# A GNN layer on eight cores: the LayerNorm's root on ScalarE, the message bias on VectorE, and two changes of order

## The chip, the cores and the metric

The kernel runs on one Trainium2 chip, on all 8 of its NeuronCores; every core takes 4 of the 32 batches and the cores do not exchange data. The metric is the device time of the slowest core in microseconds (us). PE is TensorE's matmul, PEld its weight load, DVE VectorE, ACT ScalarE, POOL GpSimd, SP SyncE.

## The reference

The input x is 32 batches of 256 nodes with 128 features. What is computed, cut to its core:

```python
h = maximum((x - mean(x)) / sqrt(var(x) + 1e-5), 0)           # over the 128 features
# the layer on h:
c = relu(bn1(conv1(hT)))                                      # 1x1 convolution over channels
x_conv = relu(bn2(conv2(c, 17 taps)) + hT)                    # 17 taps along the nodes
s = h @ w_se.T + b_se                                         # 3 numbers for each node
A = exp(-(|s_n|^2 + |s_m|^2 - 2 s_n.s_m)) * adj
x_nmp = A @ relu(h @ w_msg.T + b_msg)                         # messages
gi = [x_conv, x_nmp] @ w_ih.T + b_ih;  gh = h @ w_hh.T + b_hh # 3 gates of 128 each
r, z = sigmoid(gi_r + gh_r), sigmoid(gi_z + gh_z)
out = x + (1 - z) * tanh(gi_n + r * gh_n) + z * h
```

## The kernel before, in words

Each core holds 1024 tokens (4 batches of 256), as 8 tiles of 128 tokens or as two halves of 512 columns. Each engine has its instruction list written out by hand, and the lists meet only in semaphores; what the source says is the order on the engine. Every engine works strictly down its list, so an instruction that waits holds back everything after it.

PE's list, in stages: warm-up matmuls on a tile of ones (`warm`, L600, 17 of them before the first transposition); transposition of the normalised tiles of half 0 (`transpose_x`, L604); two matmuls that lay the message bias into PSUM (`message_bias`, L618); `conv1(0)`; the transpositions of half 1; the messages' matmuls (`messages`, L622), `conv1(1)`, the space points, the other messages; then plain 32-bit matmuls with sums of taps (L697 to L705, recorded at L597), of which the first needs `dif0` and `s01_done`; then split matmuls (high and low parts, recorded at L592): h's part of the candidate gate (`hidden_n`), the filters `a`, the distances (L649), the filters `b`, the aggregation (L657), and last the gates R (reset), N (candidate) and Z (update), L749 to L765. A gate is a sum of three parts, of h (`HID`), of the convolution (`CON`) and of the aggregate (`AGG`), each of three matmuls with 512 columns (256 for a piece of Z).

The LayerNorm: DVE takes statistics (L355) and moments (L361), adds epsilon (`var_eps`, L365) and negates the mean (L366); POOL raises `var_eps` to -0.5 (L216); DVE normalises tiles 0, 1 and 4, 5, 6 in one instruction each (`norm_apply`, L368), and ACT tiles 2, 3 and 7 in two each (`centre` L235, `scaled` L238). ACT then takes each transposed half out of PSUM with a Relu (`h_evac`, L242): this is h. DVE splits h into `h_hi` and `h_lo` (L372, L376), computes the scale and bias of the batch norms by a chain of six small instructions (L456 to L463), the sums of taps (`tap_sum`, L384) and the differences of shifted columns (`dif0`, L474, and so on). ACT takes the messages out of PSUM with a Relu (`messages_evac`, L259), the bias already being in them, and computes the exponentials (`affinity`, L251) in place; DVE multiplies these with the mask (L387), after both `base_sum` (L518).

At the end DVE and ACT follow the gates: `reset_tanh`, `reset`, `candidate` (waits for `in_mm`, the candidate gate's matmuls), `cand_tanh`, `change`, and for four pieces `update_tanh`, `kept`, `update`, output.

Of the kernel before, what the change touches and what calls it, by code (L numbers as in the profile page):

```python
# [4 lines left out]
P = 128  # L5
# [27 lines left out]
WARM_UP, WARM_STATS, WARM_VAR, WARM_RSTD = 13, 1, 1, 2  # L33
# [15 lines left out]
def gnn_layer(nc, x_tok, x_chan, mask_t, first, bias_rows, w2, wg, out):  # L49
# [3 lines left out]
    with ctx:  # L53
# [3 lines left out]
        def sem(name):  # L57
# [5 lines left out]

        brow, brow_hi, brow_low_row = sb("brow", [P, P]), sb("brow_hi", [P, P], f32r), sb("brow_low_row", [P, P])
        brow_parts, ones_r = sb("brow_parts", [P, P], f32r), sb("ones_r", [P, P], f32r)
# [7 lines left out]
        minus_half = sb("minus_half", [P, TILES])  # L73
# [6 lines left out]
        var_eps, rstd = sb("var_eps", [P, TILES, 1]), sb("rstd", [P, TILES, 1])  # L80
# [32 lines left out]
        pool_chain, ident_set, half_set, ones_set, ones_r_set, pad_set = (  # L113
            sem(n) for n in ("pool_chain", "ident_set", "half_set", "ones_set", "ones_r_set", "pad_set"))
# [3 lines left out]
        st_done, mom_done, var_done, mean_done, rstd_done, xn_done, ctr_done, xa_done = (  # L118
            sem(n) for n in ("st_done", "mom_done", "var_done", "mean_done", "rstd_done", "xn_done", "ctr_done", "xa_done"))
# [21 lines left out]
        rh_done, brow_zero, brow_hi_done, brow_low_done, bias_set, e_done, nk_done, y_done = (  # L141
            sem(n) for n in ("rh_done", "brow_zero", "brow_hi_done", "brow_low_done", "bias_set", "e_done", "nk_done",
                             "y_done"))
# [40 lines left out]
        def _(sp):  # L184
# [5 lines left out]
            sp.dma_start(wg_raw[:], wg).then_inc(s_wg, 16)  # L190
            sp.wait_ge(s_w2, 16)
# [9 lines left out]
        def _(pool):  # L201
# [9 lines left out]
            minus_half1 = minus_half[:].unsqueeze(2)  # L211
# [6 lines left out]
            pool.tensor_tensor(scale_c[:], tmp_c[:], minus_half[:, 0:2], ALU.pow).then_inc(scale_pow, 1)  # L218
# [9 lines left out]
        def _(act):  # L228
# [3 lines left out]
            act.wait_ge(brow_zero, 1)  # L232
            act.dma_start(brow[0:2], bias_rows).then_inc(s_row, 16)
# [53 lines left out]
            act.wait_ge(mean_done, 1)  # L287
            centre(2)
            centre(3)
            act.wait_ge(rstd_done, 1)  # L290
            scaled(2, 1)
            scaled(3, 2)
            act.wait_ge(mean_done, 2)
            centre(7)
            h_evac(0)
            act.wait_ge(rstd_done, 2)
            scaled(7, 3)
            h_evac(1)
# [52 lines left out]
        def _(dve):  # L351
# [6 lines left out]
            def norm_moments(k):  # L358
                dve.wait_ge(st_done, 2 * k + 2)
                for t in range(HALF_TILES * k, HALF_TILES * (k + 1)):  # L360
                    last = dve.bn_aggr(moments[:, t], stats[:, t])  # L361
                last.then_inc(mom_done, 1)
                dve.wait_ge(mom_done, k + 1)
                at = half_tiles(k)
                dve.tensor_scalar(var_eps[:, at], moments[:, at, 1:2], EPS, None, ALU.add).then_inc(var_done, 1)  # L365
                dve.tensor_scalar(minus_mean[:, at], moments[:, at, 0:1], -1.0, None, ALU.mult).then_inc(mean_done, 1)  # L366

# [46 lines left out]
            def update(q):  # L414
# [6 lines left out]
            dve.memset(brow[:], 0.0).then_inc(brow_zero, 1)  # L421
# [7 lines left out]
            dve.wait_ge(ones_set, 1)  # L429
            dve.tensor_copy(ones_r[:], ones[:]).then_inc(ones_r_set, 1)  # L430
# [4 lines left out]
            norm_stats(2)  # L435
            norm_stats(3)
            norm_moments(1)
            dve.wait_ge(rstd_done, 1)
            norm_apply(0)
            norm_apply(1)  # L440
            dve.wait_ge(s_row, 16)
            dve.tensor_copy(brow_hi[:], brow[:]).then_inc(brow_hi_done, 1)
            dve.wait_ge(brow_hi_done, 1)
            dve.tensor_scalar(brow_low_row[:], brow_hi[:].bitcast(f32), ident[:, 1:2], None, ALU.mult)\
                .then_inc(brow_low_done, 1)
            dve.wait_ge(brow_low_done, 1)
            dve.tensor_tensor(brow_parts[:], brow[:], brow_low_row[:], ALU.subtract).then_inc(bias_set, 1)
# [4 lines left out]
            dve.wait_ge(rstd_done, 2)  # L452
            for t in (4, 5, 6):
                norm_apply(t)
            dve.wait_ge(scale_pow, 1)
# [9 lines left out]
            h_hi_part(0)  # L465
            h_lo_part(0)
            h_hi_part(1)

# [3 lines left out]
            dve.wait_ge(pad_set, 1)  # L472
            dve.wait_ge(c1_act, 1)
            dve.tensor_tensor(dif0[:], shifted(c1[:, 0], UC), twice(c1[:, 1, :, 0:UC]), ALU.subtract).then_inc(d0_done, 1)  # L474
# [9 lines left out]
            h_lo_part(1)  # L484
# [64 lines left out]
            def residual(k):  # L549
# [35 lines left out]
        def _(pe):  # L585
# [18 lines left out]
            def transpose_x(k, by_act):  # L604
                for q in range(HALF_TILES):
                    t = HALF_TILES * k + q
                    if q < HALF_TILES - by_act:
                        pe.wait_ge(xn_done, (0, 2)[k] + q + 1)
                    else:
                        pe.wait_ge(xa_done, (0, 2)[k] + q - (HALF_TILES - by_act) + 1)  # L610
# [7 lines left out]
            def message_bias(q):  # L618
                pe.matmul(message_lot(q), ones_r[:], brow_parts[:].unsqueeze(1).to_broadcast([P, HALF_TILES, P]),  # L619
                          start=True, stop=False)  # L620

            def messages(q, j):  # L622
                o = message_lot(q)
                for i in range(j, HALF_TILES, MT):
                    b = (HALF_TILES * q + i) // MT
                    last = pe.matmul(o[:, i], h[:, j * HALF + b * P:j * HALF + (b + 1) * P], wm_sb, start=False,  # L626
                                     stop=i == HALF_TILES - 1)
# [30 lines left out]
            def aggregate(b):  # L658
                pe.wait_ge(aff_done, b + 1)
# [16 lines left out]
            pe.wait_ge(var_done, 1)  # L676
            warm(WARM_VAR)
            pe.wait_ge(rstd_done, 1)
            warm(WARM_RSTD)
            pe.wait_ge(ident_set, 1)  # L680
            transpose_x(0, 2)
            pe.wait_ge(ones_r_set, 1)
            pe.wait_ge(bias_set, 1)
            for q in range(2):
                message_bias(q)
            pe.wait_ge(s_first, 16)
            conv1(0)
            transpose_x(1, 1)
# [126 lines left out]
```

## Time and profile before

| | us |
|---|---|
| median of 2 runs (53.08 and 53.53) | 53.31 |
| the profiled execution's own time | 52.99 |
| its span on core 2, the slowest | 50.9 |
| spans of the other cores | 50.3 to 50.6 |
| PE busy in the span | 45.9 (90%) |
| DVE busy | 40.7 (80%) |
| ACT busy | 25.2 (50%) |
| POOL busy | 4.7 (9%) |

All times below are of core 2 and count from the start of its span, unless another core is named. Instructions of one engine overlap a little in the records: an instruction's row shows its start and its own duration, while the next in a full queue starts up to 0.1 us before that is over. A 32-bit matmul is recorded as two passes, so 17 warm-up matmuls are x34.

### The profile page before, as it was taken

The numbers are of one execution on the slowest core, as the hardware profiler recorded it, in microseconds if no ns is written. First come the engines' busy times: TensorE is split into PE (matmuls) and PEld (weight loads), VectorE is DVE, ScalarE is ACT, GpSimd is POOL, SyncE is SP. The second block draws the span as 40 slices with busy tenths as digits, with TensorE's granted clock in tenths as the row PEclk, the third lists the DMA queues.
The fourth block names the chain that finished last, engine by engine and source line by source line (L and its number), as shares of the span: only waits on it lengthen the run. The fifth ranks groups of instructions, "written<-read, shape, count | busy, mean of one in ns | idle before, by whom it ended". The sixth has DMA issues, their size and how long they took to land.

```text
span 50.9 us, 802 instructions; the slowest of 8 cores (50.3 to 50.9 us)
## 1 busy us (share of the span) xinstructions
PE 45.9 (90%) x282; PEld 40.1 (79%) x282; DVE 40.7 (80%) x100; ACT 25.2 (50%) x45; POOL 4.7 (9%) x14
## 2 busy tenths in 40 slices
PE   1999999999999999999999999999999999999000
PEld 1999995492888888899987999988887878998000
DVE  3239699979999999999999799999592494899810
ACT  0271664265999994899101940435405505753300
POOL 4400757700000000000000000000000000000000
PEclk9999999999999999999999999999999999999999
DMA  0497999844899630000000000000000000001441
GB/s 0 134 304 94 236 301 323 268 203 89 277 354 274 154 119 6 0 0 0 0 0 0 0 0 0 13 0 0 0 0 0 0 0 0 0 0 64 142 154 52
DMA packets 1879, 4.53 MB, mean 89 GB/s; under 512 B 210, under 2 KB 1364, under 8 KB 1620
## 3 DMA queue, kind: packets, MB, share of 16 engines
q1 hardware_dynamic: 1584, 4.23, 29.5%
q10 hardware_dynamic: 292, 0.26, 1.8%
q8 instruction: 2, 0.03, 0.3%
q14 instruction: 1, 0.01, 0.0%
HBM read 3.97 MB, written 0.52 MB: 88 GB/s over the span
## 4 chain that ended last, share of the span: by engine, by line
PE 90%; DVE 2%; ACT 1%; issue 1%; DVEq 0%
PE bank L592 44%; PE bank L597 19%; PE bank L602 13%; PE bank L616 4%; PE bank L626 4%; PE bank L653 2%; PE bank L611 2%; PE bank L619 1%; PE bank L635 1%; ACT tz L284 1%; DVE cand L412 1%; DVE final L418 1%; DVE ones L420 0%; DVEq L417 0%
## 5 line engine op out<-in xcount | busy, mean ns | idle before, releaser
L602 PE MATMUL bank<-ones 128*128 128x128 f32 x34 | 6.8, 393 | 1.0 <-DVE ones L420 1.0
L602 PEld LDWEIGHTS bank<-ones 128*128 128x128 f32 x34 | 6.6, 304 | 1.0 <-DVE ones L420 1.0
L592 PE MATMUL bank<-xa_hi,wa_hi 128*128 128x256 f32 x14 | 4.0, 285 | 0.0
L592 PE MATMUL bank<-xa_lo,wa_hi 128*128 128x256 f32 x14 | 4.0, 285 | 0.0
L592 PE MATMUL bank<-xa_hi,wa_lo 128*128 128x256 f32 x14 | 4.0, 284 | 0.0
L597 PE MATMUL bank<-dif,w_sum 128*128 128x256 f32 x16 | 3.8, 379 | 0.0
L253 ACT ACTIVATE bank<-bank 128x512 f32<-128x512 f32 x4 | 2.1, 588 | 3.4 <-PE bank L653 3.4
L597 PE MATMUL bank<-mask,msg 128*128 128x256 f32 x16 | 3.6, 379 | 0.0
L592 PE MATMUL bank<-xb_hi,wb_hi 128*128 128x256 f32 x12 | 3.5, 294 | 0.0
L592 PE MATMUL bank<-xb_hi,wb_lo 128*128 128x256 f32 x12 | 3.4, 286 | 0.0
L592 PE MATMUL bank<-xb_lo,wb_hi 128*128 128x256 f32 x12 | 3.4, 286 | 0.0
L355 DVE BATCH_NORM_STATS2 stats<-xt 128x6 f32<-128x128 f32 x8 | 1.8, 283 | 1.9 <-DMA xt<-x_tok 1.9
L597 PEld LDWEIGHTS bank<-dif,w_sum 128*128 128x128 f32 x16 | 2.9, 189 | 0.4
L597 PEld LDWEIGHTS bank<-mask,msg 128*128 128x128 f32 x16 | 3.0, 190 | 0.4
L592 PE MATMUL bank<-h_hi,wg_hi 128*128 128x512 f32 (+1 forms) x8 | 3.1, 386 | 0.0
L257 ACT ACTIVATE xc_hi<-xc 128x512 fp32r<-128x512 f32 x2 | 1.3, 631 | 3.5 <-DVE xc L535 3.5
L274 ACT ACTIVATE tr<-bank,bias_c 128x512 f32<-128x512 f32 x2 | 1.4, 690 | 2.9 <-PE bank L592 2.9
L395 DVE SCALAR_TENSOR_TENSOR tr<-tr,ghn 128x512 f32<-128x512 f32 x2 | 1.4, 692 | 1.7 <-ACT tr L274 1.7
L389 DVE TENSOR_TENSOR mask<-bank,mask 128x512 f32<-128x512 f32 x4 | 2.5, 683 | 0.3 <-ACT bank L253 0.3
L592 PE MATMUL bank<-h_lo,wg_hi 128*128 128x512 f32 (+1 forms) x8 | 2.7, 340 | 0.0
L592 PE MATMUL bank<-xc_hi,wg_lo 128*128 128x512 f32 (+1 forms) x8 | 2.7, 340 | 0.0
L592 PE MATMUL bank<-h_hi,wg_lo 128*128 128x512 f32 (+1 forms) x8 | 2.7, 339 | 0.0
(127 smaller groups left out, 126.4 us busy)
## 6 DMA issues: line engine op xcount, KB each, us to landing
w_raw<-w SPq DMA_DIRECT2D x1, 1088.0 KB, 9.0
mask<-mask_t SPq DMA_DIRECT2D x1, 1024.0 KB, 7.4
wg_raw<-wg SPq DMA_DIRECT2D x1, 576.0 KB, 9.9
res<-x_chan SPq DMA_DIRECT2D x1, 512.0 KB, 8.4
out<-final SPq DMA_DIRECT2D x4, 128.0 KB, 1.9
xt<-x_tok ACTq DMA_DIRECT2D x2, 128.0 KB, 3.7
xt<-x_tok SPq DMA_DIRECT2D x2, 128.0 KB, 3.1
first_sb<-first SPq DMA_DIRECT2D x1, 160.0 KB, 4.8
```

The source lines that it names most:

```text
L253: act.activation(bank[B_DIST[b]][:], bank[B_DIST[b]][:], ACT.Exp).then_inc(exp_done, 1)
L257: act.activation(xc_hi[:, halves(2 - c)], xc[:, halves(2 - c)], ACT.Relu).then_inc(xch_done, 1)
L274: act.activation(tr[:, halves(1 - c)], bank[B_R[c]][:], ACT.Tanh, bias=bias_c[:, 2:3], scale=0.5)\
L355: last = dve.bn_stats(stats[:, t], xt[:, t])
L389: dve.tensor_tensor(mask[:, b], bank[B_DIST[b]][:], mask[:, b], ALU.mult).then_inc(aff_done, 1)
L395: dve.scalar_tensor_tensor(tr[:, at], tr[:, at], 1.0, ghn[:, at], ALU.add, ALU.mult).then_inc(rg_done, 1)
L592: last = pe.matmul(out_, w, x, start=first and q == 0, stop=last_ and q == len(pairs) - 1)
L597: last = pe.matmul(out_, w, x, start=q == 0, stop=q == len(terms) - 1)
L602: pe.matmul(bank[B_WARM][:, 0:P], ones[:], ones[:], start=True, stop=True)
L611: last = pe.transpose(bank[B_TRANS[k]][:, q * P:(q + 1) * P], xt[:, t], ident[:])
L616: pe.matmul(bank[B_CONV1[k]][:], w1_sb, h[:, halves(k)], start=True, stop=True).then_inc(c1_mm, 1)
L626: last = pe.matmul(o[:, i], h[:, j * HALF + b * P:j * HALF + (b + 1) * P], wm_sb, start=False, stop=i == HALF_TILES - 1)
```

## The change

1. LayerNorm. `var_eps` and POOL's two powers go. ACT computes `std` = Sqrt(var + eps), 128x4 at a time (`deviation`), and DVE `rstd` = 1/`std` (`norm_scale`). DVE normalises three tiles of each half (0, 1, 2 and 4, 5, 6), ACT one (3 and 7). DVE takes half 1's last statistics and its moments only after normalising half 0.
2. Warm-up: 9 + 1 + 2 matmuls ahead of the transpositions and 1 behind those of half 0, in place of 13 + 1 + 1 + 2.
3. Message bias. The two bias matmuls, the five DVE instructions and the small DMA that prepared them go. A DMA on SP brings the bias as 128 equal rows (64 KB). ACT takes the messages out of PSUM with a Copy; behind `p_sum` DVE adds the bias (two instructions of 128x512), and ACT applies the Relu (two of 128x512), ahead of the exponentials. The aggregation waits for the Relu.
4. Order on DVE: `h_hi` and `h_lo` of half 0 ahead of the batch norm chain, `h_lo` of half 1 and `dif0` ahead of the sums of taps; `base_sum(2)` behind the mask's products.
5. Order on PE at the gates: h's parts of both halves of R first, then CON of both, then h's parts of the first two pieces of Z, then AGG of both halves of R, then N and the rest of Z.

```diff
-WARM_UP, WARM_STATS, WARM_VAR, WARM_RSTD = 13, 1, 1, 2
+WARM_UP, WARM_STATS, WARM_MOMENTS, WARM_H = 9, 1, 2, 1
...
+            sp.dma_start(bias_m[:], bias_rows).then_inc(s_row, 16)
...
-            for k in range(2):
-                at = half_tiles(k)
-                pool.wait_ge(var_done, k + 1)
-                pool.tensor_tensor(rstd[:, at], var_eps[:, at], minus_half1[:, at], ALU.pow).then_inc(rstd_done, 1)
...
-            act.wait_ge(brow_zero, 1)
-            act.dma_start(brow[0:2], bias_rows).then_inc(s_row, 16)
+
+            def deviation(k):
+                act.wait_ge(mom_done, k + 1)
+                act.activation(std[:, half_tiles(k)], moments[:, half_tiles(k), 1:2], ACT.Sqrt, bias=eps[:])\
+                    .then_inc(std_done, 1)
...
-                act.activation(msg[:, half_tiles(q)], message_lot(q), ACT.Relu).then_inc(ms_act, 1)
+                act.activation(msg[:, half_tiles(q)], message_lot(q), ACT.Copy).then_inc(ms_act, 1)
...
+            act.wait_ge(eps_set, 1)
+            for k in range(2):
+                deviation(k)
+                act.wait_ge(mean_done, k + 1)
+                centre(HALF_TILES * k + 3)
+                act.wait_ge(rstd_done, k + 1)
+                scaled(HALF_TILES * k + 3, k + 1)
+                h_evac(k)
...
+            for q in range(2):
+                act.wait_ge(mb_done, q + 1)
+                act.activation(msg[:, half_tiles(q)], msg[:, half_tiles(q)], ACT.Relu).then_inc(relu_done, 1)
             for b in range(CORE_B):
                 affinity(b)
...
+            def norm_scale(k):
+                dve.wait_ge(std_done, k + 1)
+                dve.reciprocal(rstd[:, half_tiles(k)], std[:, half_tiles(k)]).then_inc(rstd_done, 1)
+                dve.wait_ge(rstd_done, k + 1)
...
             norm_moments(0)
             norm_stats(2)
+            norm_scale(0)
+            for t in (0, 1, 2):
+                norm_apply(t)
             norm_stats(3)
             norm_moments(1)
...
+            norm_scale(1)
             for t in (4, 5, 6):
                 norm_apply(t)
+            h_hi_part(0)
+            h_lo_part(0)
...
-            h_hi_part(0)
-            h_lo_part(0)
             h_hi_part(1)
+            h_lo_part(1)
+            dve.wait_ge(pad_set, 1)
+            dve.wait_ge(c1_act, 1)
+            dve.tensor_tensor(dif0[:], shifted(c1[:, 0], UC), twice(c1[:, 1, :, 0:UC]), ALU.subtract).then_inc(d0_done, 1)
...
+            dve.wait_ge(s_row, 16)
+            for q in range(2):
+                dve.wait_ge(ms_act, q + 1)
+                dve.tensor_tensor(msg[:, half_tiles(q)], msg[:, half_tiles(q)],
+                                  bias_m[:].unsqueeze(1).to_broadcast([P, HALF_TILES, P]), ALU.add).then_inc(mb_done, 1)
             dve.wait_ge(wg_hi_done, 2)
             low(wg_lo[:, CON:AGG + 1], wg_raw[:, CON:AGG + 1], wg_hi[:, CON:AGG + 1]).then_inc(wg_lo_done, 1)
             base_sum(1)
-            base_sum(2)
             dve.wait_ge(s_mask, 16)
             for b in range(CORE_B):
                 affinity(b)
+            base_sum(2)
...
+                pe.wait_ge(relu_done, b // 2 + 1)
                 pe.wait_ge(aff_done, b + 1)
...
-            reset_part(0, HID, hid, first=True)
+            for c in range(2):
+                reset_part(c, HID, hid, first=True)
             pe.wait_ge(wg_lo_done, 2)
-            pe.wait_ge(xcl_done, 1)
-            reset_part(0, CON, con)
-            reset_part(1, HID, hid, first=True)
+            for c in range(2):
+                pe.wait_ge(xcl_done, c + 1)
+                reset_part(c, CON, con)
+            for q in (0, 1):
+                update_part(q, HID, hid, first=True)
             pe.wait_ge(agl_done, 2)
-            reset_part(0, AGG, agg, last_=True).then_inc(r_mm, 1)
-            pe.wait_ge(xcl_done, 2)
-            reset_part(1, CON, con)
-            reset_part(1, AGG, agg, last_=True).then_inc(r_mm, 1)
+            for c in range(2):
+                reset_part(c, AGG, agg, last_=True).then_inc(r_mm, 1)
...
             for q in range(len(PIECES)):
-                update_part(q, HID, hid, first=True)
+                if q > 1:
+                    update_part(q, HID, hid, first=True)
```

ACT's list at its start, before, with the semaphores that each instruction waits for:

```order
L231 DMA xt<-x_tok 128x256 x2
L233 DMA brow<-bias_rows 2x128 [waits brow_zero]
L236 ACT_TABLE_LOAD
L236 ACTIVATE xt<-xt,minus_mean 128x128 [waits mean_done]
L236 ACTIVATE xt<-xt,minus_mean 128x128
L240 ACTIVATE xt<-xt,rstd 128x128 [waits ctr_done,rstd_done]
L240 ACTIVATE xt<-xt,rstd 128x128 [waits ctr_done]
```

The same place now:

```order
L224 DMA xt<-x_tok 128x256 x2
L228 ACT_TABLE_LOAD [waits mom_done]
L228 ACTIVATE std<-moments,eps 128x4 [waits eps_set]
L232 ACTIVATE xt<-xt,minus_mean 128x128 [waits mean_done]
L236 ACTIVATE xt<-xt,rstd 128x128 [waits ctr_done,rstd_done]
L240 ACTIVATE h<-bank 128x512 [waits tr_done]
```

The table load stood free of any wait and now stands behind the wait for the moments. Further down ACT's list a second one has come in, between the messages' Relu and the exponentials:

```order
L328 ACTIVATE wg_hi<-wg_raw 128x768
L331 ACTIVATE msg<-msg 128x512 [waits mb_done] x2
L249 ACT_TABLE_LOAD
L249 ACTIVATE bank<-bank 128x512 [waits di_mm] x4
L253 ACTIVATE xc_hi<-xc 128x512 [waits xc_done] x2
```

Before, L253's four exponentials came directly after `wg_hi`, and there was no table load but the first.

PE's list behind the aggregation, up to N's first group, now (wg is the gates' weights, h, xc and agg the three sources; 512 columns is a half, 256 a piece of Z):

```order
L587 MATMUL bank<-xc_lo,wg_hi 128x512
L587 MATMUL bank<-xc_hi,wg_lo 128x512
L587 MATMUL bank<-h_hi,wg_hi 128x256
L587 MATMUL bank<-h_lo,wg_hi 128x256
L587 MATMUL bank<-h_hi,wg_lo 128x256
L587 MATMUL bank<-h_hi,wg_hi 128x256
L587 MATMUL bank<-h_lo,wg_hi 128x256
L587 MATMUL bank<-h_hi,wg_lo 128x256
L587 MATMUL bank<-agg_hi,wg_hi 128x512
```

The six matmuls of 256 columns stood behind N's last group before, the first three directly so; they now stand ahead of R's last parts and of all of N.

## Rows read from the trace of the kernel before

**Rows 1.** The page, granted TensorE clock in 40 slices of the span, in tenths.

```profile
PEclk9999999999999999999999999999999999999999
```

**Rows 2.** The chain that ended last, core 2: start us, us, what.

```profile
1.04 6.80 PE bank L602 x34
...
14.06 6.08 PE bank L597 x28
...
48.14 0.42 DVE final L418
```

**Rows 3.** The same chain of core 7, whose x came later.

```profile
4.58 0.39 DVE moments L361 x4
...
13.71 6.08 PE bank L597 x28
```

**Rows 4.** Warm-up passes in two short stretches, the first of core 2, the second of core 6.

```profile
4.61 1.27 PE L602 MATMUL bank<-ones 128*128 128x128 f32 x5
...
4.79 1.39 PE L602 MATMUL bank<-ones 128*128 128x128 f32 x11
```

**Rows 5.** Timeline, first 14 us: start us, us, engine line op out<-in xcount [idle before <-releaser].

```profile
2.22 1.28 ACT L236 ACT_TABLE_LOAD   x1 [2.22 <-issue]
...
4.23 0.38 DVE L361 BATCH_NORM_AGGREGATE moments<-stats 128x2 f32<-128x6 f32 x4
...
6.96 0.40 ACT L236 ACTIVATE xt<-xt,minus_mean 128x128 f32<-128x128 f32 x1 [0.23 <-DVE minus_mean L366]
...
8.28 0.86 DVE L369 TENSOR_SCALAR xt<-xt,moments,rstd 128x128 f32<-128x128 f32 x3
8.32 0.60 ACT L244 ACTIVATE h<-bank 128x512 f32<-128x512 f32 x1 [0.95 <-PE bank L611]
...
9.20 0.16 DVE L456 TENSOR_TENSOR scale_c<-scale_c,first_sb 128x2 f32<-128x2 f32 x1
...
9.79 0.41 DVE L374 CAST h_hi<-h 128x512 fp32r<-128x512 f32 x1
...
10.23 0.69 DVE L378 TENSOR_TENSOR h_lo<-h,h_hi 128x512 fp32r<-128x512 f32 x1
...
11.32 1.08 PE L616 MATMUL bank<-h,first_sb 128*128 128x512 f32 x2
...
12.81 0.72 DVE L474 TENSOR_TENSOR dif<-c 128x544 f32<-128x544 f32 x1
...
13.44 0.68 DVE L477 TENSOR_TENSOR w_sum<-w_sum 128x512 f32<-128x512 f32 x1
...
13.90 1.91 PE L597 MATMUL bank<-dif,w_sum 128*128 128x256 f32 x8
```

**Rows 6.** Timeline, 25 to 37 us, DVE and ACT.

```profile
25.33 0.75 DVE L556 SCALAR_TENSOR_TENSOR p_sum<-bank,scale_c,p_own 128x512 f32<-128x512 f32 x1
...
26.86 1.29 DVE L521 TENSOR_TENSOR base<-p_sum,h 128x512 f32<-128x512 f32 x2
...
27.76 2.05 ACT L253 ACTIVATE bank<-bank 128x512 f32<-128x512 f32 x4 [3.36 <-PE bank L653]
...
28.45 2.48 DVE L389 TENSOR_TENSOR mask<-bank,mask 128x512 f32<-128x512 f32 x4 [0.30 <-ACT bank L253]
...
30.85 0.74 DVE L528 SCALAR_TENSOR_TENSOR base<-bank,scale_c,base 128x512 f32<-128x512 f32 x1
...
33.21 0.75 DVE L535 SCALAR_TENSOR_TENSOR xc<-bank,scale_c,base 128x512 f32<-128x512 f32 x1
```

**Rows 7.** Timeline from 35 us, PE, then DVE.

```profile
35.46 0.59 PE L592 MATMUL bank<-h_hi,wg_hi 128*128 128x512 f32 x1
...
42.64 0.28 PE L592 MATMUL bank<-h_hi,wg_hi 128*128 128x256 f32 x1
...
42.91 0.69 DVE L401 TENSOR_TENSOR tr<-tr,bank 128x512 f32<-128x512 f32 x1 [0.71 <-PE bank L592]
...
45.00 0.42 DVE L412 SCALAR_TENSOR_TENSOR cand<-tz,cand 128x256 f32<-128x256 f32 x1
```

More of the change, by code:

```diff
@@ L79, in gnn_layer @@
         stats, moments = sb("stats", [P, TILES, 6]), sb("moments", [P, TILES, 2])
-        var_eps, rstd = sb("var_eps", [P, TILES, 1]), sb("rstd", [P, TILES, 1])
+        std, rstd, eps = sb("std", [P, TILES, 1]), sb("rstd", [P, TILES, 1]), sb("eps", [P, 1])
         minus_mean = sb("minus_mean", [P, TILES, 1])
@@ L111, in gnn_layer @@
             sem(n) for n in ("s_first", "s_row", "s_w2", "s_wg", "s_mask", "s_res"))
-        pool_chain, ident_set, half_set, ones_set, ones_r_set, pad_set = (
-            sem(n) for n in ("pool_chain", "ident_set", "half_set", "ones_set", "ones_r_set", "pad_set"))
+        pool_chain, ident_set, half_set, ones_set, eps_set, pad_set = (
+            sem(n) for n in ("pool_chain", "ident_set", "half_set", "ones_set", "eps_set", "pad_set"))
         rows_done, minus_rows_done, twice_rows_done, base_f_done = (
@@ L117, in gnn_layer @@
         affine_chain, scale_pow = sem("affine_chain"), sem("scale_pow")
-        st_done, mom_done, var_done, mean_done, rstd_done, xn_done, ctr_done, xa_done = (
-            sem(n) for n in ("st_done", "mom_done", "var_done", "mean_done", "rstd_done", "xn_done", "ctr_done", "xa_done"))
+        st_done, mom_done, std_done, mean_done, rstd_done, xn_done, ctr_done, xa_done = (
+            sem(n) for n in ("st_done", "mom_done", "std_done", "mean_done", "rstd_done", "xn_done", "ctr_done", "xa_done"))
         tr_done, h_done, hh_done, hl_done, c1_mm, c1_act = (
@@ L140, in gnn_layer @@
                              "cand_done"))
-        rh_done, brow_zero, brow_hi_done, brow_low_done, bias_set, e_done, nk_done, y_done = (
-            sem(n) for n in ("rh_done", "brow_zero", "brow_hi_done", "brow_low_done", "bias_set", "e_done", "nk_done",
-                             "y_done"))
+        rh_done, mb_done, relu_done, e_done, nk_done, y_done = (
+            sem(n) for n in ("rh_done", "mb_done", "relu_done", "e_done", "nk_done", "y_done"))
         def halves(k):
@@ L420, in _ @@
             dve.memset(ones[:], 1.0).then_inc(ones_set, 1)
-            dve.memset(brow[:], 0.0).then_inc(brow_zero, 1)
+            dve.memset(eps[:], EPS).then_inc(eps_set, 1)
             dve.memset(c1[:, :, :, 0:PAD], 0.0)
@@ L471, in _ @@
             tap_sum(S23, 2, 3, s23_done)
-            dve.wait_ge(pad_set, 1)
-            dve.wait_ge(c1_act, 1)
-            dve.tensor_tensor(dif0[:], shifted(c1[:, 0], UC), twice(c1[:, 1, :, 0:UC]), ALU.subtract).then_inc(d0_done, 1)
             dve.wait_ge(s01_done, 1)
@@ L483, in _ @@
                 .then_inc(pab_done, 1)
-            h_lo_part(1)
             dve.wait_ge(wg_hi_done, 1)
@@ L616, in conv1 @@
                 pe.matmul(bank[B_CONV1[k]][:], w1_sb, h[:, halves(k)], start=True, stop=True).then_inc(c1_mm, 1)
-            def message_bias(q):
-                pe.matmul(message_lot(q), ones_r[:], brow_parts[:].unsqueeze(1).to_broadcast([P, HALF_TILES, P]),
-                          start=True, stop=False)
             def messages(q, j):
@@ L625, in messages @@
                     b = (HALF_TILES * q + i) // MT
-                    last = pe.matmul(o[:, i], h[:, j * HALF + b * P:j * HALF + (b + 1) * P], wm_sb, start=False,
-                                     stop=i == HALF_TILES - 1)
+                    last = pe.matmul(o[:, i], h[:, j * HALF + b * P:j * HALF + (b + 1) * P], wm_sb, start=True,
+                                     stop=True)
                 if j == MT - 1:
@@ L675, in _ @@
             warm(WARM_STATS)
[L676 to L679, printed above, removed]
+            pe.wait_ge(mom_done, 1)
+            warm(WARM_MOMENTS)
             pe.wait_ge(ident_set, 1)
[L681 to L685, printed above, removed]
+            transpose_x(0)
+            warm(WARM_H)
             pe.wait_ge(s_first, 16)
             conv1(0)
-            transpose_x(1, 1)
+            transpose_x(1)
             for q in range(2):
```

44 lines of the change are left out of this document (8 added, 36 removed).

## The prediction

> **What bounds the kernel now.** I read the chain of waits first. It is PE nearly throughout: warm-up until 7.84, plain convolution from 14.06, and at the end DVE's last `final` at 48.14 [rows 2]. Next the timeline before 14 us, for what lets the convolution begin: its first matmul runs at 13.90 [rows 5]. From there PE has no gap worth the name: 13.90 to the first gate matmul at 35.46 [rows 5, 7] is 21.56 us of work that no edit touches, as long as its inputs come in time. So the time is three things: when the convolution begins, what PE then waits for, and the tail behind it.
>
> The start. On core 2 the warm-up ends at 7.84, and the normalised tiles wait for it. On core 7 x came later, its first moments end at 4.58+0.39 = 4.97 against core 2's 4.23+0.38 = 4.61, and yet its convolution begins in the chain at 13.71 against 14.06 [rows 2, 3, 5]. What held core 2 is PE's pace: its warm-up passes still start (1.27-0.42)/4 = 0.21 us apart at 5 us, while core 6's start (1.39-0.28)/10 = 0.11 apart [rows 4], the ratio of the clock's two levels (1.2 and 2.4 GHz). The granted clock reads 9 all along [rows 1], so only the pace shows it. Core 2's 34 passes would need 33 x 0.21 and one length, 7.3, and took 6.80: its last five ran at the fast pace, after some 6 us of nothing but warm-up.
>
> The tail. N's second half reaches DVE at 42.91 and DVE's last instruction starts at 48.14, 5.23 later: addition, tanh on ACT, `change`, and from 45.00 four pieces of 0.87 us back to back on DVE [rows 2, 7]. The chain itself goes over PE's last group, and yet DVE has no pause either: 45.00 + 4 x 0.87 = 48.48, and it ends at 48.14+0.42 = 48.56. The two paths end together, so a delay of either is paid in full.
>
> **The LayerNorm.** Let m be the end of the first moments. Before, the table load ran from 2.22 to 3.50, beside the wait for x [rows 5]. Now it stands behind the wait for the moments, so its 1.28 comes onto the path: m+0.05 to m+1.33. The Sqrt of 128x4 has no row; it lies between DVE's small operations, 0.16, and ACT's 128x128 with a bias, 0.40 [rows 5]. I take 0.30, nearer to its own engine's row. The reciprocal I take as another small DVE operation, 0.17 (bounds 0.16 and 0.40, as for the Sqrt). With hand-overs of 0.04, `rstd` is there at m+1.9, and three tiles of 0.86 end at m+2.8. In that time POOL's powers, some 1.0 each, are gone, but DVE had been too busy to use the first of them early. Transposition and hand-over take 0.5, `h_evac(0)` 0.60: m+3.9. Sqrt 1 stands behind it on ACT: m+4.2; reciprocal m+4.35; tiles 4 to 6 end at m+5.22. Before, they ended at 9.14, m+4.53 [rows 5]. Then transposition, `h_evac(1)`, `conv1(1)` at m+6.49, and its successors on PE take 13.90-11.32 = 2.58 as before: PE is ready at m+9.07.
>
> The Trainium skill, page "ScalarE: Activation LUTs", section "What ACT_TABLE_LOAD costs", gives 280 ns plus 0.833 ns per element for an ACTIVATE with a bias operand, an estimate of 0.28 for this Sqrt; the sum would be the same.
>
> **DVE's order.** Behind tile 6 DVE works without a pause: `h_hi` 0.41, `h_lo` 0.69, batch norm chain 9.79-9.20 = 0.59, `h_hi` 0.41, `h_lo` 0.69, `dif0` 13.44-12.81 = 0.63, first sum of taps 0.68 [rows 5]. That is 4.10, less some 0.2 of overlap: m+9.13, and the first matmul, for which the sum is now the last input, 0.15 later: m+9.3. So DVE decides by a hair over PE. Core 2 was at 13.90 = m+9.29: no change there. But the warm-up no longer covers a late x: 12 matmuls at the slow pace are 24 passes of 0.21 from 1.04, to 6.2, and even a core with m = 4.97 now sets the time, 0.36 later. Slower by **0 to 0.36**; I take 0.35, since one of eight cores is likely to be that late.
>
> **The message bias.** The two bias matmuls (0.70 on PE) lay mostly in the wait for h, five DVE instructions go, a DMA of 1 KB goes and one of 64 KB comes in behind the two weight tensors on SP, ahead of a wait that ends at 11.1; nobody needs it before 26. All that is in the sum above or costs nothing; that PE needs no bias for `conv1(0)` is why m+4.03 is possible there. The new work is in the middle. DVE's list, against before: the second sum S0123 starts at m+9.13+0.65 = m+9.8, before 13.44 = m+8.83, so 0.98 later; `h_lo` of half 1, 0.60, no longer stands behind it: +0.38. On core 2's clock `p_sum` starts at 25.71. The two additions (like L521, 0.69, 0.60 apart) end at 27.7, the second Relu (a copy of this size is between `h_evac`'s 0.60 and 0.64) at 28.3, the second table load at 29.65. Exponentials begin 1.9 later than 27.76, and `own_sum` waits for one `base_sum` more: 33.3 in place of 30.85 [rows 6]. From there the convolution's second half `xc` starts 2.36 later, 35.66 for 33.21, ends at 36.4, ACT's high part at 37.05, DVE's low part at 37.8, and the aggregate's low parts (two of 0.69, 0.61 apart) at 39.05. The aggregation itself is not held: it needs its first product at 31.0 and begins at 32.2.
>
> **The order at the gates** is the cover for this. PE, from 35.46: h's parts of R 0.9 and 0.7, to 37.06; CON of half 1 needs its low part at 37.08; CON of half 2 from 37.76 needs 37.8; Z's h parts to 39.2; AGG needs 39.05. Everything arrives within 0.1 of when it is wanted. I put 0.1 to 0.2 of waiting there, 0.15. The cover has no reserve: any further delay on DVE or ACT before that is paid one for one.
>
> **The tail.** The six matmuls of Z moved ahead of N take 6 x 0.12 = 0.72, by (42.64-35.46)/30 = 0.24 for 512 columns [rows 7] and half that for 256. N's second half comes 0.72 later, and with it everything behind it on DVE. PE's own end does not move; DVE's does. **+0.72.**
>
> **The sum.** 0.35 + 0.15 + 0.72 = 1.22. The profiled execution took 52.99; 54.2. The two runs were 0.1 and 0.5 above that one; I add 0.2 for it: **54.4 us**, 2.0% over the median of 53.31. Bounds of the unknown prices: all short, no late core: 52.99+0.72 = 53.7; Sqrt, reciprocal twice each long (+0.1, +0.23, both times, and PE waiting): 55.1. 2% is about what a measurement of this kernel can tell from no change; 54.38 is the border, and the forecast lies on it.
>
> **Rivals.**
> *The clock.* PE now has nothing to do from 6.2 to about m+2.2, and again before `conv1(0)`; the warm-up was one piece before. For: core 2 was still slow at 5 us after four of continuous work [rows 4], so a core may not have changed pace by 6.2. Against: the gap is 0.7 us. If one core changes only behind `conv1(0)` and the transpositions (0.92 and 0.44 at the fast pace), that is 1.36 more on PE, of which 0.9 reaches the convolution: 55.3. If it changes later still, 56.5. Chance 0.15.
> *A table load costs more than its row.* After the only one, nothing was queued for 1.4 us, so no row here can show it. The same page and section of the Trainium skill state a drain of about 1380 ns beside the 1283 of the load at each change of set; the trace agrees on the load, 1.28. As a mechanism of this kernel: 1.4 behind the first load moves the whole chain, and 1.4 behind the second makes PE wait at CON and AGG, where there is no reserve: 54.4+2.8 = 57.2. Chance 0.10.
> *Not slower: the load does not wait.* If ACT runs the first table load before the moments are there, as it did at 2.22, the chain to the convolution is shorter by 1.28, which more than pays the tail: 53.1. It decides as soon as the load's row starts before 4.6. For: ACT is idle from 1.6 on. Against: in the list the load stands behind the wait. Chance 0.10.
> *The tail or the head is cheaper:* the two half-gates do not hold N back because PE would have waited there anyway, or m+9.3 is 0.5 too late: 53.6. Chance 0.15.
>
> **Chances.** Forecast 0.50 (its own range 53.8 to 55.1), clock 0.15, drain 0.10, free load 0.10, cheaper 0.15. Slower by over 2%: 0.27 of the forecast's half, and clock and drain: 0.52. Faster by over 2% (under 52.24) only from the free load at its best: 0.04. Within: 0.44. The range reaches from the free load's 53.1 to 55.9, over the clock's 55.3; it leaves out the drain and what is faster.
>
> **What the profile after would show.** ACT's first table load right behind the moments, and the Sqrt at its end. DVE without a gap from tile 4 to the first sum of taps, and the convolution's first matmul released by that sum, at m+9.3. A second table load ahead of the exponentials, which start near 29.7; PE's waits at CON under 0.2. N's second addition near 43.8 to 44.2, and from there 5.2 to DVE's last start; PE's last group done over half a microsecond before DVE needs it. I am wrong if the load starts before the moments, if an ACTIVATE starts much behind a load's end, if `conv1` passes take twice their 0.54, or if N's second addition is not 0.7 later against the first gate matmul.

## The result, and the profile after

The changed kernel's median is 54.94 us over 12 runs (54.08 to 59.43), against 53.14 over 10 runs of the kernel before. The ratio of the comparison is 1.0241, 95% interval 1.019 to 1.0292: 2.4% slower, 54.4 on the scale of the 53.14. The ratio counts only executions within 1.5% of the kernel's fastest in which neither die is over 1% longer than the other at a lower clock; only four of this kernel's 14 executions are such, so most of those in which a core's clock fell are left out, and the median of all runs lies 0.5 above the ratio.

The profiled execution took 54.6, its span 52.7, on core 3. Four of its cores, with span and mean granted TensorE clock:

```profile
core 2: 51.5 us, clock 0.985
core 3: 52.7 us, clock 0.964
core 4: 51.9 us, clock 0.995
core 5: 52.3 us, clock 0.990
```

Core 3 stands out with its clock. Seven stretches of core 3: us, length, then PE, PEld, DVE, ACT and POOL busy (x instructions), granted clock, DMA share, GB/s.

```profile
5.00:6.00 1.00, 0.69 (x7) 0.50 (x5) 0.52 (x3) 0.99 (x1) 0.00 (x0) 1.00 0.80 130
6.00:7.00 1.00, 0.00 (x0) 0.00 (x0) 0.34 (x2) 0.90 (x4) 0.00 (x0) 1.00 0.80 269
7.00:8.00 1.00, 0.66 (x4) 0.52 (x5) 1.00 (x5) 0.38 (x1) 0.00 (x0) 1.00 0.96 305
8.00:9.00 1.00, 0.68 (x4) 0.39 (x3) 0.78 (x8) 0.72 (x3) 0.06 (x1) 0.51 0.92 284
9.00:9.50 0.50, 0.48 (x1) 0.49 (x2) 0.37 (x2) 0.41 (x3) 0.50 (x1) 0.50 1.16 366
11.00:11.50 0.50, 0.50 (x5) 0.50 (x4) 0.50 (x6) 0.00 (x0) 0.00 (x0) 0.56 0.66 255
12.00:13.00 1.00, 1.00 (x8) 0.73 (x7) 0.55 (x2) 1.00 (x2) 0.00 (x0) 1.00 0.06 18
```

PE has nothing to do from 6 to 7, is busy two thirds of 7 to 8, and from 8 to 11.5 the granted clock is near 0.50, the lower level of 1.2 GHz. In [rows 1] it was 9 in every slice. The seven warm-up passes in 0.69 us, between 5 and 6, show that this core had reached the fast pace before the pause; its clock came up and then fell.

How long PE paused, on core 3 and then on core 1, whose granted clock stayed at 1.00 (timeline of PE):

```profile
1.04 4.65 PE L597 MATMUL bank<-ones 128*128 128x128 f32 x24 [1.04 <-DVE ones L419]
7.34 0.91 PE L606 MATMUL bank<-ident,xt 128*128 128x128 f32 x4 [1.65 <-DVE xt L368]
...
15.05 1.90 PE L592 MATMUL bank<-dif,w_sum 128*128 128x256 f32 x8
```

```profile
1.04 4.76 PE L597 MATMUL bank<-ones 128*128 128x128 f32 x24 [1.04 <-DVE ones L419]
7.27 0.86 PE L606 MATMUL bank<-ident,xt 128*128 128x128 f32 x4 [1.47 <-DVE xt L368]
...
8.91 1.10 PE L611 MATMUL bank<-h,first_sb 128*128 128x512 f32 x2 [0.56 <-ACT h L240]
```

A pause of 1.65 us stands before the fall on core 3, one of 1.47 without any fall on core 1, and one of 1.31 without any on core 7. So not every pause of this kind brings a fall.

Beside core 3, core 5, whose clock stayed up but whose x came latest. The chains that ended last, of core 3 and then of core 5 (start us, us, what):

```profile
4.54 0.39 DVE moments L356 x4
...
5.01 1.28 ACT L228
...
6.30 0.30 ACT std L228
...
6.63 0.19 DVE rstd L364
6.84 0.36 DVE xt L368
...
9.02 2.04 PE bank L611 x2
11.07 0.68 PE bank L606 x4
11.75 0.89 PE bank L617 x8
12.64 0.92 PE bank L611 x2
```

```profile
4.79 0.39 DVE moments L356 x4
...
5.25 1.28 ACT L228
...
9.22 1.10 PE bank L611 x2
10.31 0.54 PE bank L606 x4
10.86 0.89 PE bank L617 x8
...
14.34 6.35 PE bank L592 x28
```

Both read as the prediction has it up to `conv1(0)`: the table load (L228, 1.28) begins behind the moments, the Sqrt lasts 0.30 and begins 0.01 behind the load's end, the reciprocal 0.19. At `conv1(0)` (L611) core 3 needs 2.04 where core 5 needs 1.10. Core 5's convolution begins at 14.34, which is m+9.17 with m, the end of the first moments, at 4.79+0.38 (the timeline gives the moments 0.38, the chain 0.39). The six cores beside these two have m+9.17 or m+9.18. Core 3's begins at 15.05, m+10.13 with m = 4.92: 0.96 is the clock.

The middle and the end on core 3, DVE and ACT, against [rows 6, 7] (timeline):

```profile
26.80 0.75 DVE L546 SCALAR_TENSOR_TENSOR p_sum<-bank,scale_c,p_own 128x512 f32<-128x512 f32 x1
27.46 1.29 DVE L551 TENSOR_TENSOR msg<-msg,bias_m 128x512 f32<-128x512 f32 x2
...
28.18 1.23 ACT L331 ACTIVATE msg<-msg 128x512 f32<-128x512 f32 x2 [2.66 <-DVE msg L551]
29.43 1.28 ACT L249 ACT_TABLE_LOAD   x1
30.73 2.05 ACT L249 ACTIVATE bank<-bank 128x512 f32<-128x512 f32 x4
...
36.59 0.58 PE L587 MATMUL bank<-h_hi,wg_hi 128*128 128x512 f32 x1
...
44.82 0.69 DVE L400 TENSOR_TENSOR tr<-tr,bank 128x512 f32<-128x512 f32 x1 [0.67 <-PE bank L587]
...
50.02 0.42 DVE L417 SCALAR_TENSOR_TENSOR final<-cand,res 128x256 f32<-128x256 f32 x1
```

The exponentials follow the second load's end within 0.02 and `p_sum` by 3.93. From the first gate matmul to N's second addition it is 8.23 (8.35 to 8.39 on the other cores), before 42.91-35.46 = 7.45; from there to DVE's last start 5.20, before 5.23.

So the 1.8 us by which core 3's span exceeds that of core 2 before are: m later by 0.31 (4.92 for core 2's 4.61), the chain from m to the convolution shorter by 0.12, the clock 0.96, the gates 0.78, and -0.13 in the rest. Without the fall on core 3 the slowest core would have been core 5, at 52.3. Against core 2 before, its 1.4 us are: the convolution later by 0.44 (14.34 for 13.90), the work to the first gate matmul 0.09, the gates 0.92, and -0.06 in the rest. What the clock added to the slowest core of this execution is thus 0.4 us and not 0.96.

### The profile page after: what moved, and what is told of

It is laid out like the page before. It is cut to its first block, busy times and chain, and to the rows that moved or that the text cites. A ratio compares the mean times of both kernels' runs of the same rounds, so it can differ in the third digit from the quotient of the medians.

```text
span 52.7 us, 787 instructions; the slowest of 8 cores (51.5 to 52.7 us)
## 1 busy us (share of the span) xinstructions
PE 45.3 (86%) x272; PEld 38.6 (73%) x272; DVE 41.3 (78%) x99; ACT 27.4 (52%) x48; POOL 2.8 (5%) x12
## 4 chain that ended last, share of the span: by engine, by line
PE 74%; DVE 7%; DMA 5%; ACT 5%; issue 3%; DVEq 0%; ACTq 0%
PE bank L587 41%; PE bank L592 18%; PE bank L611 6%; DMA xt<-x_tok 5%; PE bank L617 4%; PE bank L606 3%; DVE cand L411 2%; ACT L228 2%; PE bank L644 2%; DVE stats L350 2%; ACT h L240 1%; PE bank L626 1%; DVE final L417 1%; ACT tz L280 1%; DVE moments L356 1%
## 5 line engine op out<-in xcount | busy, mean ns | idle before, releaser
L597 PE MATMUL bank<-ones 128*128 128x128 f32 x26 | 5.3, 382 | 1.0 <-DVE ones L419 1.0
L597 PEld LDWEIGHTS bank<-ones 128*128 128x128 f32 x26 | 4.9, 288 | 1.0 <-DVE ones L419 1.0
L606 PEld LDWEIGHTS bank<-ident,xt 128*128 128x128 f32 x8 | 1.3, 183 | 3.1 <-issue 1.8
L253 ACT ACTIVATE xc_hi<-xc 128x512 fp32r<-128x512 f32 x2 | 1.3, 632 | 4.2 <-DVE xc L525 4.2
L611 PE MATMUL bank<-h,first_sb 128*128 128x512 f32 x4 | 3.1, 874 | 0.3 <-ACT h L240 0.3
L606 PE MATMUL bank<-ident,xt 128*128 128x128 f32 x8 | 1.8, 343 | 1.6 <-DVE xt L368 1.6
L587 PE MATMUL bank<-xc_hi,wg_hi 128*128 128x512 f32 (+1 forms) x8 | 2.8, 348 | 0.0
```

Of the source, the lines that this page charges most:

```text
L253: act.activation(xc_hi[:, halves(2 - c)], xc[:, halves(2 - c)], ACT.Relu).then_inc(xch_done, 1)
L587: last = pe.matmul(out_, w, x, start=first and q == 0, stop=last_ and q == len(pairs) - 1)
L597: pe.matmul(bank[B_WARM][:, 0:P], ones[:], ones[:], start=True, stop=True)
L606: last = pe.transpose(bank[B_TRANS[k]][:, q * P:(q + 1) * P], xt[:, t], ident[:])
L611: pe.matmul(bank[B_CONV1[k]][:], w1_sb, h[:, halves(k)], start=True, stop=True).then_inc(c1_mm, 1)
```

## The experiments

Each ran on one chip with the kernel before, with which it is compared; "R to N" is the time from the first gate matmul to N's second addition in the profile, m the end of the first moments. Theory: the sum of the prediction, to which the clock of a single core now has to be added. Rivals: the gates' order is hidden or pure loss, the start is bound otherwise, the fall of the clock is no matter of PE's gaps.

**The new order of the gates alone**, in the kernel before: item 5 of the change, nothing else.

> The kernel before with the new order of the gates alone. Sum theory: the six matmuls of Z stand ahead of N, N's second addition on DVE starts 0.72 us later against the first gate matmul, and DVE's tail has no slack: 0.7 us slower than before (53.8 to 54.0). Rival, the move is hidden (PE's end decides, which does not move): within 0.2 us of before, with N's second addition at the same distance.

53.82, ratio 1.0113 (1.0035 to 1.0191). R to N is 8.16 on every core for 7.45. The move of Z's six matmuls costs 0.71 in the order and, by the ratio, 0.6 in the time: the tail was as tight as it looked.

```diff
-            reset_part(0, HID, hid, first=True)
+            for c in range(2):
+                reset_part(c, HID, hid, first=True)
...
+            for q in (0, 1):
+                update_part(q, HID, hid, first=True)
```

**The old order in the changed kernel**: the same hunk taken back.

> The changed kernel with the old order of the gates. Sum theory: the tail gives back 0.72, but CON of half 1 is then wanted 0.7 us before its low part is there and AGG some 0.55 before its own, so PE waits 1.2 to 1.3 us in all in place of 0.15: net 0.3 to 0.5 slower than the changed kernel. Rival, the new order is pure loss: 0.7 faster than the changed kernel, no wait at CON.

55.43, ratio 1.0429 (1.0338 to 1.052), against the changed kernel's 1.0241: slower, as the sum had it. PE's timeline on core 0, undisturbed by the clock:

```profile
36.39 0.40 PE L587 MATMUL bank<-h_hi,wg_lo 128*128 128x512 f32 x1
37.51 0.47 PE L587 MATMUL bank<-xc_hi,wg_hi 128*128 128x512 f32 x1 [0.72 <-DVE xc_lo L531]
```

PE waits 0.72 for `xc_lo`, and R to N is 8.82, against 7.45 for the same order in the kernel before: 1.37 of waiting, 0.1 over what was expected. Against the new order's 8.37 that is 0.45 slower on cores whose clock stayed up, within the 0.3 to 0.5 of the sum. The new order therefore pays for itself as long as DVE and ACT are as late as the change makes them, and only then. Some of the ratio is again clock: in all four of its executions three or four cores had a mean clock of 0.956 to 0.968.

**The first table load early**, by a Sqrt on a spare tile ahead of the wait:

```diff
             act.wait_ge(eps_set, 1)
+            act.activation(scrap[:], eps[:], ACT.Sqrt)
             for k in range(2):
```

> The changed kernel with one Sqrt of 128x1 on a spare tile ahead of the wait for the moments, so that ACT's first table load runs while x is on its way. Sum theory: first Sqrt right behind the moments, the convolution begins 1.2 us earlier against the moments (m+7.9 to m+8.1, m the end of the first moments); PE has no gap between warm-up and transpositions: 1.2 to 1.7 us faster than the changed kernel, 53.0 to 53.6. Rival, DVE's list or PE's warm-up bounds the start anyway: under 0.5 us faster.

53.33, ratio 0.9984 (0.9941 to 1.0027). The convolution begins at m+7.95 on core 0, and in ten executions no core was under 0.974. The load's place was worth 1.2 directly, and the clock on top. Not every core gains so much: the slowest, core 1, begins at m+8.95, as its `conv1(0)` waits 1.49 for the first weights' DMA (`first_sb`). With the load gone from the path, that transfer can bound the start.

**The same with one wait less and no added instruction.** The built list puts waits that do not fit on the Sqrt in front of the load. DVE sets `eps` before the moments, so ACT need not ask for it:

```diff
-            act.wait_ge(eps_set, 1)
             for k in range(2):
                 deviation(k)
```

> The changed kernel without ACT's wait for epsilon's tile. DVE sets that tile before the moments on which the Sqrt waits anyway; with one wait less, the built list has the first table load free of any wait, and no instruction is added. Sum theory (the place of the load in the list is what costs in the start): the load runs near 1.7, the convolution begins at m+7.9 to m+8.1, no core's clock falls between warm-up and conv1: 1.2 to 1.7 faster than the changed kernel, as the kernel with the extra small Sqrt was. Rival, the small extra Sqrt itself warmed something up: no gain.

53.05, ratio 0.9985 (0.994 to 1.0029). ACT's timeline on core 0:

```profile
1.64 1.28 ACT L228 ACT_TABLE_LOAD   x1 [1.64 <-PEq L794]
```

With that one wait, on something long done, gone, the changed kernel is as fast as the one before. The convolution begins at m+7.95 or m+7.96 on three cores and between m+8.1 and m+8.7 on the others, later than was expected for those. The clock did not stay up throughout either: in one of ten executions, at 54.89, core 3 had a mean of 0.945 and a span of 53.1.

**More warm-up in the changed kernel**, in PE's gaps:

```diff
-WARM_UP, WARM_STATS, WARM_MOMENTS, WARM_H = 9, 1, 2, 1
+WARM_UP, WARM_STATS, WARM_MOMENTS, WARM_H = 9, 1, 3, 3
...
             warm(WARM_MOMENTS)
+            pe.wait_ge(std_done, 1)
+            warm(1)
+            pe.wait_ge(rstd_done, 1)
+            warm(1)
```

> The changed kernel with five more warm-up matmuls in PE's gaps: one more behind the moments, one behind the Sqrt, one behind the reciprocal, two more behind the transpositions of half 0. Clock theory: no core shows the granted clock at 0.5 in the first 14 us, and the slowest core is the one with the latest x: 0.4 to 0.8 us faster than the changed kernel, near 54.2. Rival, the fall of one core's clock has nothing to do with the gaps: cores at 0.96 to 0.97 as before, same time. Rival, the extra matmuls hold up the transpositions on cores still at the slow pace: up to 0.4 slower.

54.35, ratio 1.0196 (1.0127 to 1.0265), and in four executions no core was under 0.974; of the changed kernel's 14 executions 13 had a core at 0.968 or less, and the one that had none is its fastest, 54.08. The load still stands in the path, m+9.17 as ever, and the slowest core of the profiled execution (core 7, 52.6) is the one with the latest x, m = 5.52. Of the time this took 0.6 off the medians of all runs and 0.5% off the ratio; the intervals overlap, so the size is open, the clock is not.

A mean clock alone does not say where the clock was low. In a later kernel (both table loads early, old gates) core 3 has 0.969, and its granted clock is 1.00 until 48 us and near 0.50 only behind that, at the end of PE's work, where it costs nothing. In the changed kernel's executions the cores at 0.968 or less were also longer than the median of the others, by 0.4 us at least and by 0.6 or more in all but one case; that tells these falls from those at the end.

**Less warm-up in the kernel before**, 17 to 11:

```diff
-WARM_UP, WARM_STATS, WARM_VAR, WARM_RSTD = 13, 1, 1, 2
+WARM_UP, WARM_STATS, WARM_VAR, WARM_RSTD = 9, 1, 1, 0
```

> The kernel before with 11 warm-up matmuls ahead of the transpositions in place of 17, nothing else. Clock theory: PE now has a gap of 0.5 to 1.5 us ahead of the transpositions; the tiles are transposed up to 0.7 sooner, and in some executions a core shows the granted clock at 0.5 around 8 to 12 us (mean 0.96 to 0.97), which never happened with 17: slowest core 0.3 to 1.0 us slower in those, up to 0.3 faster in others. Rival, gaps do not matter for the clock: no core under 0.98, time equal or up to 0.3 faster.

54.19, ratio 1.0174 (1.0108 to 1.0241). All four executions have one to six cores at 0.965 to 0.968; the 17 executions of the kernel before beside it have none under 0.979. Two stretches of core 5:

```profile
6.00:7.00 1.00, 0.16 (x1) 0.14 (x1) 0.97 (x8) 0.87 (x3) 0.64 (x2) 1.00 0.75 266
...
9.00:10.00 1.00, 1.00 (x2) 0.23 (x1) 0.93 (x8) 0.00 (x0) 0.51 (x2) 0.50 0.88 331
```

The same picture without any Sqrt: the last five warm-up passes in 0.52 us, so at the fast pace, then PE idle from 5.52 to 6.84, and the granted clock near 0.50 from 8 on. Again the pause is not enough by itself: core 6 of the same execution paused from 5.58 to 6.96 and kept its clock. There is a second form that the granted clock does not show. On core 0 (mean clock 0.999), whose 22 warm-up passes took 5.20 for core 5's 4.48 and never reached the fast pace, two passes of `conv1(0)` took 1.68 where most cores of this execution need 1.02:

```profile
9.35 1.68 PE L616 MATMUL bank<-h,first_sb 128*128 128x512 f32 x2
```

**POOL's power in the changed kernel**, in place of Sqrt and reciprocal:

> The changed kernel with POOL's power in place of the Sqrt and the reciprocal (DVE adds epsilon again), so that there is one table load and it stands free; all else as changed. Sum theory: first half's scale at m+1.4 in place of m+1.9, second half's 0.2 to 0.3 later because POOL needs 1.1; convolution at m+9.2 to m+9.5; the exponentials 1.28 earlier, no wait at CON, and fewer falls of the clock since PE's gap is 0.5 shorter: 0 to 0.7 faster than the changed kernel. Rival, the Sqrt path is what makes it slow, POOL would be a gain of 1.2 or more.

```diff
-            act.wait_ge(eps_set, 1)
-            for k in range(2):
-                deviation(k)
+            for k in range(2):
...
+                pool.wait_ge(std_done, k + 1)
+                pool.tensor_tensor(rstd[:, at], std[:, at], minus_half1, ALU.pow).then_inc(rstd_done, 1)
```

54.01, ratio 1.0176 (1.0128 to 1.0225). m+9.26 on core 0, R to N 8.06, no wait at CON; one of four executions had a core at 0.968. POOL's power, 1.03 and 1.01, and the late Sqrt path (m+9.17) are nearly equal in the start. With the table load off the path the Sqrt's convolution begins at m+7.95, 1.3 earlier than POOL's.

**The second table load early as well**, by an Exp on a spare tile, with the new and then with the old order of the gates:

```diff
             act.activation(wg_hi[:, CON:AGG + 1], wg_raw[:, CON:AGG + 1], ACT.Copy).then_inc(wg_hi_done, 1)
+            act.activation(scrap2[:], eps[:], ACT.Exp)
             for q in range(2):
                 act.wait_ge(mb_done, q + 1)
```

> The kernel of the early first table load, with one Exp of 128x1 on a spare tile added right behind the copy of the gates' high weights, ahead of the messages' Relu, so that the second table load runs while ACT waits for DVE's additions. Sum theory: exponentials 1.28 us earlier against the first convolution matmul, the low parts come 1.2 before PE wants them, no wait at CON, first gate matmul to N's second addition 8.16 as in the kernel before with the new gate order alone: 0.15 to 0.25 faster than the early first load alone. Rival, the wait at CON has another source: no difference.

53.77, ratio 1.0108 (1.0049 to 1.0168). R to N is 8.07, so the wait at CON did come from the second load. In the profiled execution, at 54.97, core 7 shows that an early load does not rule out a fall of the clock: its x came late (m = 5.58), PE paused 0.96 ahead of the transpositions, and between 9.8 and 13 the granted clock is 0.50; its span is 53.2.

> Both table loads early, and the old order of the gates. Sum theory: the low parts are in time for the old order too (wanted 0.7 us sooner, and they come 1.28 sooner), so the tail gives back 0.72 without a wait in its place: 0.5 to 0.9 faster than the early first load alone, 0.4 to 0.9 faster than the kernel before (52.4 to 52.9). Rival, DVE is still too late for the old order: first gate matmul to N's second addition 8.0 or more, no gain over the early loads.

53.53, ratio 1.0093 (1.0053 to 1.0132). In the compute this too did what was expected: R to N 7.55 to 7.64, and DVE's last instruction ended at 47.5 to 48.1 on all cores, earlier than the kernel before (47.7 to 48.6). In the time both kernels missed, by some 0.6. On core 2 of this one the last `final` ends at 48.11 and the span at 51.7, 3.6 behind, where the kernel before has 2.34. Its outputs' issues, to landing:

```profile
DMA to landing us min/median/max: 1.9/2.5/3.4
```

before on core 2:

```profile
DMA to landing us min/median/max: 1.9/1.9/2.0
```

And the page's table of queues has, for the kernel with both loads early and then for the changed one:

```profile
q14 instruction: 2, 0.02, 0.3%
```

```profile
q14 instruction: 1, 0.01, 0.0%
```

The page counts what lies inside the span. On core 2 of the kernel before, the transfer of that queue lies behind 52, after the last output has landed; here it lies before 52, beside the last outputs, and takes 1.6% of the 16 engines' time between 45 and 52, where the next kernel's core 1 has 0.4%. So it comes earlier and is slower. The built list of ACT has 62 instructions in both kernels with the Exp, 61 in the changed kernel and in that with the small Sqrt.

**Both loads early, old gates, 61 instructions**: the edits of the last kernel, but the first load by the wait left out and not by the small Sqrt.

> As the kernel with both table loads early and the old order of the gates, but with the first load free by way of the wait left out, so that ACT's list has one instruction less (61 as in the changed kernel, in place of 62). The compute should end as there, near 47.5 to 48.1. Theory of the instruction fetch (the transfer on the instruction queue runs beside the last outputs when ACT's list has 62): the last output lands 1.9 to 2.1 after its issue on every core, span 2.3 to 2.5 behind DVE's last instruction, 52.3 to 52.8 in all. Rival, the output is slow because the cores end together: 3.3 to 3.4 for the last output on some cores as there, 53.2 to 53.6.

52.46, ratio 0.9878 (0.9828 to 0.9928): faster than the kernel before by 1.2%, and than the changed one by more than 3%. The page has one transfer on that queue inside the span. The longest landing of an output is 2.0 to 2.4 over the cores, and on core 1 it is 2.1:

```profile
DMA to landing us min/median/max: 1.8/2.0/2.1
```

**Padding ACT's list in the kernel before** to 62, by four small Copies in its idle time:

```diff
+            act.wait_ge(half_set, 1)
+            for n in range(4):
+                act.activation(scrap[:, n:n + 1], minus_half[:, 0:1], ACT.Copy)
             act.wait_ge(mean_done, 1)
```

> The kernel before with four Copies of 128x1 on a spare tile in ACT's idle time while x is on its way, so that ACT's built list has 62 instructions in place of 58. They end before 4.5, where ACT waits anyway. Theory of the instruction fetch (its place depends on the length of ACT's list): a slow transfer on the instruction queue runs beside the last outputs, the last output lands 3.3 or so after its issue in place of 2.0, span 0.5 to 1.3 longer. Rival, what slowed the outputs in the kernel with both loads early was bound to its other edits: output as before, time within 0.2 of before.

53.86, ratio 1.0111 (1.0043 to 1.018). Core 1's last `final` ends at 47.99, its span at 51.8; its outputs:

```profile
DMA to landing us min/median/max: 1.9/2.6/3.6
```

The page again has 2 on the instruction queue, and on seven of the eight cores the longest landing is 2.7 or more (2.0 to 2.3 in the kernel before). Core 6, the one without, has a span of 51.6 for another reason, a convolution that begins at m+10.07. Four instructions that nobody waits for cost 0.6 us by the ratio (0.2 to 1.0 by its interval), most of it at the other end of the kernel. That the length of the list moves that transfer is shown by two pairs of kernels; that the transfer is what slows the outputs is the obvious reading, and no run here tests it apart.

**One more warm-up matmul at two places** in the fastest kernel (9 to 10, and 1 to 2 behind the transpositions):

> The same with one more warm-up matmul at the start and one more behind the transpositions of half 0. Clock theory: fewer cores at a mean clock of 0.97; 0 to 0.3 faster than without, and up to 0.2 slower where the pace is still slow at 6 us. Rival: no difference.

52.50, ratio 0.9885 (0.9823 to 0.9946): no difference. In the profile of the kernel without the two, PE pauses at most 0.43 ahead of the transpositions, so little is left there to fill.

## Why the prediction was right, and where it missed

*Direction and size.* 54.4 was forecast; the ratio stands for 54.4 and the median of all runs is 54.94, both inside the range. The sum for the profiled execution was 54.2, and it took 54.6. The sum's 1.22 is close to the 1.4 of core 5, whose clock stayed up; the other 0.4 of the slowest core is the clock, which the sum does not have. That 54.4 and 54.4 agree so well is in part luck: 0.2 of the 54.4 was added for the spread between runs and not for the clock, and the ratio leaves out most executions in which the clock fell further or on more cores.

*The table load on the path, m+1.9 for the scale:* right. Load 1.28, Sqrt 0.30 as taken, reciprocal 0.18. `rstd` at m+1.90 on core 3. The convolution at m+9.17 where m+9.3 was forecast; PE was ready then too, as said, by a hair. For the Sqrt the trace has 0.30, where the estimate from the Trainium skill, page "ScalarE: Activation LUTs", section "What ACT_TABLE_LOAD costs", was 0.28.

*A late x adds 0.35:* the mechanism is there (core 5, m = 5.17, span 52.3), the size was about right for that core, 0.44, but the slowest core was slowest for another reason. This is the step that failed: the clock was left out of the sum. It got a chance of 0.15 as a rival, and in 13 of 14 executions at least one core had it. It was priced at 0.9 for one core, and 0.96 was measured there, but the agreement is luck, for the mechanism was another. The rival had a core that is still slow when the warm-up ends and changes pace too late; cores 4, 5 and 6, whose warm-up was slow to its end (24 passes in 5.49), did the transpositions and `conv1(0)` at the full pace. Core 3 had reached the fast pace, and its clock fell again. The rival's own form shows only in the kernel with less warm-up, where `conv1(0)` took 1.68 and 1.67 on cores 0 and 3. The size of the gap was wrong too: it was put at 0.7, from a warm-up at the slow pace until 6.2. On core 3 the fast pace itself ended the warm-up at 5.69, and the gap was 1.65. That the gap matters is shown from both sides, by the two warm-up experiments; why core 3 fell, and core 1 with a gap of 1.47 did not, is open.

*The drain around a load:* in this trace the Sqrt begins 0.01 behind the first load's end and the exponentials 0.02 behind the second's, and the second load begins 0.02 behind the end of the messages' Relu. The same page and section of the Trainium skill state some 1380 ns of drain at each change of set. Nothing of that size shows at either load, and the measurement decides.

*The free load:* the rival that would have made it not slower was priced at 53.1 with the load in front of the wait. Made so, the kernel took 53.05.

*The message bias:* exponentials 3.94 after `p_sum` by the working, 3.93 measured. (For `xc` of the second half the working writes 2.36 later where its own starts, 35.66 and 33.21, are 2.45 apart; what follows goes on from 35.66.) The wait at CON was put at 0.15. R to N of 8.37 on core 5 gives 0.2 against the 8.16 of the kernel before with the new order, and 0.3 against the 8.06 of the changed kernels in which no second load is late. What item 4 of the change, DVE's order, is worth by itself no run shows.

*The order of the gates:* +0.72 forecast, +0.71 measured alone. That it is a cover for DVE's lateness is shown by the reverse experiment, 1.37 of waiting in its place.

## What to carry to other kernels

Where two waits stand ahead of an ACTIVATE that needs a new table, look at the built list for where the load has come to stand: one wait fewer, on something that was long done, moved 1.28 us off the path. A time that is the slowest of eight cores takes a gap of PE's before the first heavy stretch at its worst, not at its mean, so a warm-up that ends early is paid for. A warm-up counted in matmuls ends soonest on the core that reaches the fast pace soonest, and there the gap is longest. A move that covers a late input is a loss as soon as the input is in time: undo it together with what made the input late.

## What was not expected of the hardware

A pause of PE of 1.65 us (5.69 to 7.34), and in the kernel with less warm-up one of 1.32 (5.52 to 6.84), was followed by a granted clock near 0.50 from 8 to 11.5 us, on cores which had just reached the fast pace. Cores with pauses of 1.47 and 1.38 in the same executions kept their clock, and which core falls is open. And with 62 instructions in ACT's list, in place of 61 or of 58, a transfer on the instruction queue lay beside the last outputs, slower than elsewhere, and the longest landing of an output went from 2.0 to 3.4 or 3.6 us. What sets that length, and why some cores of one execution (4, 5 and 6 of the kernel with both loads early and the old gates, spans 50.3 to 50.8) suffer less, is open.
